# A decoder layer on eight cores: constants written by GpSimd, the first loads over two queues, and a rearranged first batch

## The chip, the cores and the metric

The kernel runs on the 8 cores of one Trainium2 chip. Each core works on 2 of the 16 batches with its own copy of the weights; nothing is exchanged between cores. The metric is the device time of the slowest core, in microseconds (us). Engines are named as in the profile: PE (TensorE, "PEld" its weight loads), DVE (VectorE), ACT (ScalarE), POOL (GpSimd), SP (SyncE, here only a DMA issuer). A name with a q (SPq, ACTq) is the engine's sequencer, which issues DMAs.

## The reference

```python
x = x + attn(layernorm(x), W_qkv, W_out, s)      # 32 query heads, 8 kv heads of 64, rope, masked band, sink in the softmax
x = x + xattn(layernorm(x), ctx, Wq, w_kc_q, w_kc_kv, W_qr, W_kr, Wo)   # latent attention, 16 heads
x = x + ffn(layernorm(x), router_w, norm_w, gate_w, up_w, down_w)        # 8 experts, 2 chosen per token
```

`x` is (16, 128, 256) in float32. In the self attention the mask removes the keys with `q >= k` and `q < k + 64`; rope turns only the first 16 of each 32 columns. The router breaks ties of its ranking with a strict triangle of 8 by 8.

## The kernel before, in words

Every engine has its own hand-written list of steps, and semaphores join them. The 128 tokens of a batch lie on the 128 partitions. What follows is the first batch's start, where the change is.

**Loads.** SP issues nearly all DMAs, in the order in which they stand: the tokens `X` of both batches (256 KB), the first chunk of the qkv weights in two column halves of 256 KB (`ld_first` is raised by the first half, `ld_stage[0]` by the second), chunk 1 (512 KB), the mask, the sink, chunks 2 to 5, then `wqr_sb`, `wkcq_sb` in two parts and more. ACT issues the identity `ident_sb` and the rope table `rope_sb` as its first two instructions. A chunk is what one projection reads: chunk 0 for `k`, 1 to 4 for `q0` to `q3`, 5 for `v`.

**The chain of the first batch.** DVE takes statistics of both batches (L843), then `xn = x - mean` (L850). PE turns `xn` with the identity (L409, `turn_norm(0)`), ACT copies it to `xn_whole` (L1234), and PE projects it chunk by chunk (L454, `project(0, ...)`; each projection is four matmul records, two for each column half of the chunk). Then each of `k`, `q0`, `q1`, ... goes through ACT (`take_plain`, L1255), DVE (`rotate`, L937, with `rope_sb`, and `add_rotated`, L948), a turn on PE (L409, `turn_qk`) and ACT (`take_qk`, L1261 and L1266) before `scores(n)` (L489) can use it. `peaks(n)` on DVE (L968) adds the mask and finds each row's peak, `exponentials(n)` on ACT (L1289) follows, POOL divides by the sums (L1488).

**Between them** ACT (L1229), POOL (L1516) and DVE (L914, `split`) make high and low halves of the chunks for the second batch. PE also folds weights of the cross attention; `fold_queries(0)` (L562) is the first such step and waits for `wqr_sb` and the first part of `wkcq_sb`. Two PSUM banks take the turns alternately; `TURNS` lists who comes when, and each turn waits until the one two places ahead of it has been read out.

**Order on PE**, as written: `turn_norm(0)`, `k`, `q0`, turn `k`, `q1`, turn `q0`, `scores(0)`, turn `q1`, `q2`, `q3`, `scores(1)`, turn `q2`, `turn_norm(1)`, `v`, `fold_queries(0)`.

```python
sp.dma_start(X[:], x.rearrange("b s d -> s b d")).then_inc(ld_x, 16)
for half in range(2):
    cols = slice(half * 512, (half + 1) * 512)
    sp.dma_start(landing(0)[0][:, cols], wqkv[:, 0, cols]).then_inc((ld_first, ld_stage[0])[half], 16)
```

## Time and profile before

| what | value |
|---|---|
| median of 3 runs | 144.24 us (143.12, 144.24, 146.45) |
| the profiled execution | 143.25 us |
| span of its slowest core (core 0) | 141.4 us |
| spans of the other seven cores | 138.6 to 139.6 us |
| PE busy on core 0 | 128.6 us, 91% |
| DVE, ACT, POOL busy | 98.3, 96.1, 64.7 us |

The span runs from a core's first instruction to its last; 1.85 us of the 143.25 lie around it. The profile lists for each group of instructions its busy time and what ended the idle time before it, and for each DMA the time from its issue to its landing, which includes what it waits for behind others. The eight cores run the same program, so a difference between them shows what the memory did to each.

### The profile page before, as it was taken

The numbers are of one execution on the slowest core, as the hardware profiler recorded it, in microseconds if no ns is written. First come the engines' busy times: TensorE is split into PE (matmuls) and PEld (weight loads), VectorE is DVE, ScalarE is ACT, GpSimd is POOL, SyncE is SP. The second block draws the span as 40 slices with busy tenths as digits, with TensorE's granted clock in tenths as the row PEclk, the third lists the DMA queues.
The fourth block names the chain that finished last, engine by engine and source line by source line (L and its number), as shares of the span: only waits on it lengthen the run. The fifth ranks groups of instructions, "written<-read, shape, count | busy, mean of one in ns | idle before, by whom it ended". The sixth has DMA issues, their size and how long they took to land.

```text
span 141.4 us, 2991 instructions; the slowest of 8 cores (138.6 to 141.4 us)
## 1 busy us (share of the span) xinstructions
PE 128.6 (91%) x942; PEld 95.4 (67%) x942; DVE 98.3 (70%) x428; ACT 96.1 (68%) x302; POOL 64.7 (46%) x87
## 2 busy tenths in 40 slices
PE   0179869999999999999999999999999999989992
PEld 0024354698769687786969696775979767778892
DVE  0727799998596965647699260884885969489771
ACT  4124647999969688879959799689475494634430
POOL 1002220424999774995959699913205040330000
DMA  5799999993089997999100000000000000000011
GB/s 118 143 276 314 289 234 249 216 359 137 0 264 223 292 374 251 265 290 367 63 5 0 0 5 0 0 2 0 5 2 0 0 0 0 5 2 0 0 39 39
DMA packets 5696, 17.07 MB, mean 121 GB/s; under 512 B 1488, under 2 KB 2384, under 8 KB 5200
## 3 DMA queue, kind: packets, MB, share of 16 engines
q1 hardware_dynamic: 5392, 16.77, 40.9%
q8 instruction: 8, 0.13, 0.4%
q10 hardware_dynamic: 288, 0.10, 0.3%
q14 instruction: 8, 0.07, 0.2%
HBM read 16.61 MB, written 0.26 MB: 119 GB/s over the span
## 4 chain that ended last, share of the span: by engine, by line
PE 79%; DVE 9%; DMA 5%; ACT 3%; issue 2%; SPq 0%; DVEq 0%; ACTq 0%
PE turn_ps L409 13%; PE score_ps L489 9%; PE proj_ps L454 8%; PE pv_ps L527 8%; PE y_ps L416 5%; PE y_ps L426 5%; PE y_ps L418 5%; DMA stage<-in_wqkv 5%; PE proj_ps L622 4%; PE proj_ps L416 3%; PE proj_ps L607 3%; PE proj_ps L562 3%; PE proj_ps L426 3%; PE proj_ps L585 2%; PE proj_ps L422 2%
## 5 line engine op out<-in xcount | busy, mean ns | idle before, releaser
L1289 ACT ACTIVATE probs<-probs,neg_peak 128x129 f32<-128x129 f32 (+1 forms) x96 | 37.3, 394 | 1.5 <-DVE neg_peak L968 1.4
L1488 POOL TENSOR_TENSOR probs<-probs,inv_sum 128x1024 f32<-128x1024 f32 (+2 forms) x16 | 23.0, 1446 | 25.3 <-DVE inv_sum L984 25.2
L1289 ACT ACTIVATION_READ_ACCUMULATOR probs<-probs,neg_peak 128x1 f32 x96 | 18.4, 192 | 0.0
L968 DVE CUSTOM_DVE_ANT_0 probs<-score_ps,mask_sb,probs 128x128 f32<-128x128 f32 x64 | 18.2, 346 | 0.0
L1509 POOL TENSOR_TENSOR big_w_lo<-stage,big_w_hi 128x256 fp32r<-128x256 f32 x24 | 16.8, 736 | 2.9 <-ACT big_w_hi L1229 2.9
L409 PE MATMUL turn_ps<-ident_sb,probs 128*128 128x128 f32 x112 | 16.2, 277 | 0.3 <-POOL probs L1528 0.2
L409 PEld LDWEIGHTS turn_ps<-ident_sb,probs 128*128 128x128 f32 x112 | 12.6, 141 | 5.1 <-issue 2.4
L454 PE MATMUL proj_ps<-stage,xn_whole 128*128 128x512 f32 x24 | 14.1, 736 | 1.5 <-DMA stage<-in_wqkv 1.5
L489 PE MATMUL score_ps<-k_t,q_t 64*128 64x128 f32 x192 | 13.9, 285 | 0.7 <-ACT q_t L1266 0.7
L489 PEld LDWEIGHTS score_ps<-k_t,q_t 64*128 64x128 f32 x192 | 11.6, 187 | 3.7 <-issue 2.0
L914 DVE TENSOR_TENSOR head_out_lo<-pv_ps,head_out_hi 128x512 fp32r<-128x512 f32 x12 | 8.2, 687 | 7.4 <-ACT head_out_hi L1309 7.4
L1229 ACT ACTIVATE big_w_hi<-stage 128x1024 fp32r<-128x1024 f32 x10 | 10.3, 1052 | 2.9 <-DMA stage<-in_wqkv 2.9
L1509 POOL TENSOR_TENSOR wout_lo<-stage,wout_hi 128x256 fp32r<-128x256 f32 x16 | 11.2, 732 | 2.0 <-ACT wout_hi L1229 2.0
L1309 ACT ACTIVATE head_out_hi<-pv_ps 128x512 fp32r<-128x512 f32 x12 | 7.1, 594 | 6.6 <-PE pv_ps L527 6.6
L454 PEld LDWEIGHTS proj_ps<-stage,xn_whole 128*128 128x128 f32 x24 | 5.1, 233 | 7.7 <-issue 6.4
L914 DVE TENSOR_TENSOR big_w_lo<-stage,big_w_hi 128x1024 fp32r<-128x1024 f32 x6 | 8.1, 1366 | 2.8 <-ACT big_w_hi L1229 2.8
L937 DVE SCALAR_TENSOR_TENSOR rot<-proj_ps,ln_also,rope_sb 128x256 f32<-128x256 f32 x16 | 7.0, 476 | 4.3 <-ACT roped L1255 4.3
L1498 POOL TENSOR_TENSOR roped<-rot 128x128 f32<-128x128 f32 x12 | 6.2, 541 | 7.1 <-DVE rot L937 7.1
L1303 ACT ACTIVATE probs_t<-turn_ps 128x512 f32<-128x512 f32 x11 | 6.6, 596 | 3.7 <-PE turn_ps L409 3.7
L416 PE MATMUL y_ps<-wout_hi,head_out_hi 128*128 128x256 f32 x32 | 8.6, 302 | 0.0
L527 PE MATMUL pv_ps<-probs_t,v_n 128*64 128x512 f32 x32 | 8.6, 614 | 0.0
L418 PE MATMUL y_ps<-wout_lo,head_out_hi 128*128 128x256 f32 x32 | 7.9, 279 | 0.0
(159 smaller groups left out, 298.1 us busy)
## 6 DMA issues: line engine op xcount, KB each, us to landing
stage<-in_experts SPq DMA_DIRECT2D x6, 512.0 KB, 12.8
stage<-in_wqkv SPq DMA_DIRECT2D x5, 512.0 KB, 9.4
stage<-in_wout SPq DMA_DIRECT2D x4, 512.0 KB, 11.1
wq_sb<-in_wq SPq DMA_DIRECT2D x2, 1024.0 KB, 6.8
wo_sb<-in_wo_t SPq DMA_DIRECT2D x1, 2048.0 KB, 15.4
wkcq_sb<-in_wkcq_t SPq DMA_DIRECT2D x2, 768.0 KB, 18.3
wqr_sb<-in_wqr_t SPq DMA_DIRECT2D x1, 768.0 KB, 14.3
stage<-in_wqkv SPq DMA_DIRECT2D x2, 256.0 KB, 7.1
```

Source lines behind the costliest of these rows:

```text
L409: return nc.tensor.transpose(dst, src, ident_sb[:])
L416: nc.tensor.matmul(ps, left[0], right[0], start=start and i == 0, stop=False)
L418: nc.tensor.matmul(ps, left[0], right[1], start=False, stop=False)
L426: last = nc.tensor.matmul(ps, left[1], right[0], start=False, stop=stop and i == len(pairs) - 1)
L454: last = nc.tensor.matmul(proj_bank("proj", b, seq)[:], xn_whole[:, c, :], chunk[:, c, :], start=c == 0, stop=c == DC - 1)
L489: last = nc.tensor.matmul(score_ps[j][:, m * P:(m + 1) * P], queries_of(n)[rows_j, m, :], k_t[b][rows_j, u, :], start=True, stop=True)
L527: last = nc.tensor.matmul(pv_ps[j * HD:(j + 1) * HD, :], values, probs_t[j][:], start=True, stop=True)
L914: return nc.vector.tensor_tensor(dst, whole, hi.bitcast(F32), ALU.subtract)
L968: last = nc.vector.tensor_tensor_reduce(out=rows[buf][:, h, 1:P + 1], in0=score_ps[half][:, i * P:(i + 1) * P], in1=(mask_sb if masked els ...
L1289: last = nc.scalar.activation(rows[buf][:, h, 0:count], rows[buf][:, h, 1:1 + count], ACT.Exp, bias=neg_peak[:, buf, h:h + 1], scale=-1.0, ...
L1488: last = nc.gpsimd.tensor_tensor(probs[n % 4][:, part, :], probs[n % 4][:, part, :], inv_sum[:, n % 4, part][:, :, None].to_broadcast([P, ...
L1509: last = nc.gpsimd.tensor_tensor(lo[:, cols], landing(k)[0][:, cols], hi[:, cols].bitcast(F32), ALU.subtract)
```

## The change

Four things are changed together.

1. POOL writes the identity, the mask and the triangle itself with `affine_select` on a tile of zeros; their three DMAs (64, 64 and 32 KB) are gone. The identity is POOL's first work after the zeros, `turn_norm(0)` now waits for it (`ident_made`), and `peaks(0)` for the mask and the triangle.
2. The tokens are loaded by batch: batch 0 by SP, batch 1 by ACT, each with its own semaphore. DVE now goes through statistics, mean and `xn` of batch 0 before it waits for batch 1. The first column half of chunk 0 stays with SP, the second half goes to ACT's queue. The rope table is issued by ACT after `take_tokens(0)`. The sink comes behind chunk 2.
3. On PE, `scores(0)` stands between the two halves of `q2`, which is ahead of the turn of `q1`, and `turn_norm(1)` is ahead of the turn of `q2` (in `TURNS`, ACT's list and PE's list).
4. On DVE, `peaks(0)` is ahead of `split(2)`, and `split(0)` no longer waits for the rope table.

```diff
-            sp.dma_start(X[:], x.rearrange("b s d -> s b d")).then_inc(ld_x, 16)
-            for half in range(2):
-                cols = slice(half * 512, (half + 1) * 512)
-                sp.dma_start(landing(0)[0][:, cols], wqkv[:, 0, cols]).then_inc((ld_first, ld_stage[0])[half], 16)
+            sp.dma_start(X[:, 0, :], x[0]).then_inc(ld_x[0], 16)
+            sp.dma_start(landing(0)[0][:, 0:512], wqkv[:, 0, 0:512]).then_inc(ld_first, 16)
             load_chunk(1, wqkv[:, 1])
-            sp.dma_start(mask_sb[:], mask).then_inc(ld_const, 16)
-            sp.dma_start(sink_sb[:], sink.partition_broadcast(P)).then_inc(ld_const, 16)
             load_chunk(2, wqkv[:, 2])
+            sp.dma_start(sink_sb[:], sink.partition_broadcast(P)).then_inc(ld_sink, 16)
...
-            nc.scalar.dma_start(ident_sb[:], ident).then_inc(ld_ident, 16)
-            nc.scalar.dma_start(rope_sb[:], rope).then_inc(ld_rope, 16)
+            nc.scalar.dma_start(X[:, 1, :], x[1]).then_inc(ld_x[1], 16)
+            cols = slice(512, 1024)
+            nc.scalar.dma_start(landing(0)[0][:, cols], wqkv[:, 0, cols]).then_inc(ld_stage[0], 16)
             act.wait_ge(zeroed, 1)
             nc.scalar.activation(table_keeper[:], no_mask[:, 0:1], ACT.Exp)
             take_tokens(0)
+            nc.scalar.dma_start(rope_sb[:], rope).then_inc(ld_rope, 16)
             split(0)
...
             nc.gpsimd.memset(no_mask[:], 0.0).then_inc(zeroed, 1)
-            pool.wait_ge(ld_const, 16 * 2)
+            pool.wait_ge(zeroed, 1)
+            nc.gpsimd.affine_select(out=ident_sb[:], in_=no_mask[:], pattern=[[1, P]], compare_op=ALU.not_equal,
+                                    fill=1.0, base=0, channel_multiplier=-1).then_inc(ident_made, 1)
+            constants()
+            pool.wait_ge(ld_sink, 16)
...
-            scores(0)
+            project(0, "q2", lambda: scores(0))
             turn_qk(0, "q1")
-            project(0, "q2")
             project(0, "q3")
             scores(1)
+            turn_norm(1)
             turn_qk(0, "q2")
-            turn_norm(1)
...
-            dve.wait_ge(ld_rope, 16)
-            split(0)
+            split(0)
+            dve.wait_ge(ld_rope, 16)
...
+            peaks(0)
             split(2)
-            dve.wait_ge(ld_const, 16 * 2)
-            peaks(0)
```

PE, from the last matmul of `q1` to the turn of `q1`, before (`stage3` is chunk 3, which `q2` reads; `roped1` is `q0`, `roped2` is `q1`):

```order
L409 MATMUL turn_ps0<-ident_sb,roped1 128x128 [waits xn_t_ready,roped_done]
L409 MATMUL turn_ps0<-ident_sb,roped1 128x128 x3
L489 MATMUL score_ps0<-k_t0,q_t0 128x128 [waits k_ready,q_ready]
L489 MATMUL score_ps1<-k_t0,q_t0 128x128
...
L409 MATMUL turn_ps1<-ident_sb,roped2 128x128 [waits k_ready,roped_done]
L409 MATMUL turn_ps1<-ident_sb,roped2 128x128 x3
L454 MATMUL proj_ps1<-stage3,xn_whole 128x512 [waits ld_stage3,xn_t_ready,rot_done]
L454 MATMUL proj_ps1<-stage3,xn_whole 128x512
```

The same place on PE in the changed kernel:

```order
L408 MATMUL turn_ps0<-ident_sb,roped1 128x128 [waits xn_t_ready,roped_done]
L408 MATMUL turn_ps0<-ident_sb,roped1 128x128 x3
L455 MATMUL proj_ps1<-stage3,xn_whole 128x512 [waits ld_stage3,xn_t_ready,rot_done]
L490 MATMUL score_ps0<-k_t0,q_t0 128x128 [waits k_ready,q_ready]
L490 MATMUL score_ps1<-k_t0,q_t0 128x128
...
L455 MATMUL proj_ps1<-stage3,xn_whole 128x512
L408 MATMUL turn_ps1<-ident_sb,roped2 128x128 [waits k_ready,roped_done]
L408 MATMUL turn_ps1<-ident_sb,roped2 128x128 x3
```

Half of `q2` moved ahead of `scores(0)` and half behind it, and both are ahead of the turn of `q1`.

DVE, from the sums that finish `q1` to the first peaks, before:

```order
L948 TENSOR_TENSOR roped2<-rot0 128x8x16 [waits rot_done]
L948 TENSOR_TENSOR roped2<-rot0 128x8x16
L914 TENSOR_TENSOR big_w_lo<-stage2,big_w_hi 128x1024 [waits w_hi]
L965 MEMSET gate_keeper 128x1 [waits scored,sink_ready,ld_const]
L968 ISA probs0,neg_peak<-score_ps0,mask_sb,probs0 128x128
```

The same place on DVE in the changed kernel:

```order
L946 TENSOR_TENSOR roped2<-rot0 128x8x16 [waits rot_done]
L946 TENSOR_TENSOR roped2<-rot0 128x8x16
L963 MEMSET gate_keeper 128x1 [waits sink_ready,scored,tri_made,mask_made]
L966 ISA probs0,neg_peak<-score_ps0,mask_sb,probs0 128x128
L966 ISA neg_peak 128x1
```

The low half of chunk 2 moved from ahead of the peaks to behind them.

POOL, from its first work on, before (the ISA row sets up the engine's code):

```order
L1546 MEMSET no_mask 128x128
L1520 ISA
L1520 TENSOR_SCALAR probs0<-sink_sb 128x4x2 [waits ld_const]
L1520 TENSOR_SCALAR probs1<-sink_sb 128x4x2
L1520 TENSOR_SCALAR probs2<-sink_sb 128x4x2
```

The same place on POOL in the changed kernel:

```order
L1557 MEMSET no_mask 128x128
L1559 ISA [waits zeroed]
L1559 AFFINE_SELECT ident_sb<-no_mask 128x128
L1548 AFFINE_SELECT mask_sb<-no_mask 128x128
L1551 AFFINE_SELECT mask_sb<-mask_sb 128x128 [waits mask_made]
L1553 AFFINE_SELECT tri_sb<-no_mask 128x64
L1520 TENSOR_SCALAR probs0<-sink_sb 128x4x2 [waits ld_sink]
```

Four selects stand where POOL waited for the sink, and they wait for nothing but the zeros.

## Rows read from the trace of the kernel before

**Rows 1.** All cores: span, mean granted TensorE clock.
```profile
core 0: 141.4 us, clock 1.000
...
core 1: 139.3 us, clock 1.000
...
core 5: 139.6 us, clock 1.000
```

**Rows 2.** Core 0 by stage: busy time (instructions), PEclk, DMA share, GB/s.
```profile
0.00:7.80 7.80, 0.67 (x3) 0.32 (x3) 3.42 (x18) 1.87 (x3) 0.39 (x5) 1.00 0.69 139
7.80:14.60 6.80, 6.80 (x10) 2.60 (x11) 2.81 (x7) 2.48 (x3) 0.87 (x4) 1.00 1.00 302
14.60:20.40 5.80, 3.94 (x28) 2.21 (x26) 5.21 (x10) 4.00 (x6) 2.08 (x2) 1.00 1.01 264
20.40:40.00 19.60, 19.56 (x166) 13.58 (x167) 17.19 (x73) 16.68 (x62) 8.87 (x11) 1.00 0.69 189
```

**Rows 3.** Timeline: first fold_queries on cores 0, 1, 5; start, us, what.
```profile
28.07 1.97 PE L562 MATMUL proj_ps<-wkcq_sb,wqr_sb 96*64 96x128 f32 x32
...
26.00 1.97 PE L562 MATMUL proj_ps<-wkcq_sb,wqr_sb 96*64 96x128 f32 x32
...
26.15 1.97 PE L562 MATMUL proj_ps<-wkcq_sb,wqr_sb 96*64 96x128 f32 x32 [0.33 <-DMA wkcq_sb<-in_wkcq_t]
```

**Rows 4.** Timeline of core 0, 0 to 14.6 us; bracket: idle before, releaser.
```profile
4.07 0.75 DVE L843 BATCH_NORM_STATS2 ln_st<-X 128x6 f32<-128x256 f32 x2 [4.07 <-DMA X<-in_x]
...
6.33 0.38 ACT L1234 ACTIVATE xn_whole<-turn_ps 128x256 f32<-128x256 f32 x1 [3.11 <-PE turn_ps L409]
...
7.79 6.78 PE L454 MATMUL proj_ps<-stage,xn_whole 128*128 128x512 f32 x8 [1.50 <-DMA stage<-in_wqkv]
...
9.62 0.50 PEld L454 LDWEIGHTS proj_ps<-stage,xn_whole 128*128 128x128 f32 x2 [1.35 <-DMA stage<-in_wqkv]
```

**Rows 5.** DMA issues of core 0: KB each, median us from issue to landing.
```profile
X<-in_x SPq DMA_DIRECT2D x1, 256.0 KB, 3.2
...
ident_sb<-in_ident ACTq DMA_DIRECT2D x1, 64.0 KB, 3.1
...
mask_sb<-in_mask SPq DMA_DIRECT2D x1, 64.0 KB, 7.0
...
rope_sb<-in_rope ACTq DMA_DIRECT2D x1, 32.0 KB, 6.7
```

**Rows 6.** Line L369 (two column halves): issues, landings on core 0, on core 1.
```profile
L369 SPq DMA_DIRECT2D stage<-in_wqkv x2: 432/448/463, 1.2 to 1.7; - x2
...
DMA to landing us min/median/max: 6.4/7.1/7.9
...
DMA to landing us min/median/max: 3.9/4.8/5.6
```

**Rows 7.** Timeline of core 1, 6 to 14 us.
```profile
6.81 5.55 PE L454 MATMUL proj_ps<-stage,xn_whole 128*128 128x512 f32 x8 [0.47 <-ACT xn_whole L1234]
...
10.74 0.83 POOL L1520 TENSOR_SCALAR probs<-sink_sb 128x8 f32<-128x8 f32 x4 [9.81 <-DMA sink_sb<-in_sink]
```

**Rows 8.** Core 5, first half of wkcq_sb (line L377): issue and landing.
```profile
L377 SPq DMA_DIRECT2D wkcq_sb<-in_wkcq_t x1: 708/708/708, 9.1 to 9.1; - x1
...
DMA to landing us min/median/max: 16.9/16.9/16.9
```

**Rows 9.** Timeline of core 0, 18 to 26 us.
```profile
18.73 1.16 PE L489 MATMUL score_ps<-k_t,q_t 64*128 64x128 f32 x16 [0.69 <-ACT q_t L1266]
...
20.31 1.21 DVE L914 TENSOR_TENSOR big_w_lo<-stage,big_w_hi 128x1024 fp32r<-128x1024 f32 x1
...
20.93 3.60 PE L454 MATMUL proj_ps<-stage,xn_whole 128*128 128x512 f32 x8
...
25.55 0.66 PE L409 MATMUL turn_ps<-ident_sb,roped 128*128 128x128 f32 x4
```

**Rows 10.** The page's costliest groups: GpSimd on 128x128, two inputs.
```profile
L1498 POOL TENSOR_TENSOR roped<-rot 128x128 f32<-128x128 f32 x12 | 6.2, 541 | 7.1 <-DVE rot L937 7.1
```

More of the change, by code:

```diff
@@ L183, in decoder_layer @@
         y_ps = bank("y_ps")
[L186 removed]
+        ld_x = [sem(f"ld_x{b}") for b in range(NB)]
+        ld_sink, ld_ctx = sem("ld_sink"), sem("ld_ctx")
+        ident_made, mask_made, tri_made = sem("ident_made"), sem("mask_made"), sem("tri_made")
         ld_rope = sem("ld_rope")
@@ L438, in turn_norm, with project @@
                 last.then_inc(ln_turned, 1)
-            def project(b, what):
+            def project(b, what, between=nothing):
                 seq = PROJ.index(what)
@@ L860, in first_norms @@
                 for b in range(NB):
+                    dve.wait_ge(ld_x[b], 16)
                     statistics(b, b)
-                dve.wait_ge(stats, NB)
-                for b in range(NB):
-                    last = nc.vector.bn_aggr(ln_mv[:, b, :], ln_st[:, b, :])
-                yield from then(last)
-                for b in range(NB):
+                    dve.wait_ge(stats, b + 1)
+                    yield from then(nc.vector.bn_aggr(ln_mv[:, b, :], ln_st[:, b, :]))
                     center_tokens(b, b)
```

25 lines of the change are left out of this document (18 added, 7 removed).

## Prediction

> **What bounds the kernel now.** I read the spans of the cores first [rows 1]: core 0 needs 141.4 us, cores 1 and 5 need 139.3 and 139.6. The metric is the slowest core, so the question is what core 0 suffered that the others did not. The table by stage [rows 2] says where PE, the busiest engine, is free: 7.13 of the first 7.8 us, none of 7.8 to 14.6, 1.86 of the 5.8 us to 20.4, and 0.04 of the 19.6 us behind that. From about 20 us on PE is full. The timeline of one step behind that point confirms it [rows 3]: `fold_queries(0)` starts at 28.07 on core 0, at 26.00 on core 1 and at 26.15 on core 5, and from there to the end it is 113.3, 113.3 and 113.45 us. The whole difference between the cores is made before 28 us, and **the span is the start of fold_queries(0) plus 113.4**. All the rest of the prediction is about that one start.
>
> What is late at the beginning is data. On core 0 `xn_whole` is ready at 6.71, but the first matmul of `k` waits to 7.79 for the first half of chunk 0, and its second half to 9.62 [rows 4]. Both halves were issued by 1.7 us and took 6.4 and 7.9 us; on core 1 they took 3.9 and 5.6 [rows 6], and there PE starts at 6.81, when the tokens let it [rows 7]. The first 7.8 us moved 139 GB/s, the next stage 302 [rows 2]. The eight matmuls of `k` and `q0` end at 14.57 on core 0 and at 12.36 on core 1: 2.21 us, which is the 2.07 between the two starts of the fold. 1.1 of it is the wait for the second half (9.62 against 6.81 + 1.7), the rest is PE's clock: on core 0 the eight took 6.78 us, 0.85 each, while eight of the same shape take 3.60 at 21 us [rows 9], twice the rate, the levels of 1.2 and 2.4 GHz (the granted clock column reads 1.00 in both). On core 1, where PE ran from 6.81 without a gap, the eight took 5.55, so its last ones were fast already [rows 7].
>
> A second limit is close behind. `fold_queries(0)` reads the first part of `wkcq_sb`, which on core 5 was issued at 9.1 and landed 16.9 later, at 26.0, and PE waited 0.33 us for it [rows 3, 8]. A PE that is earlier than that waits for the DMA queue instead.
>
> **The change part by part.**
>
> *Tokens by batch.* Now DVE starts at 4.07, does both statistics in 0.75 and more behind them, and `xn_whole` is there 2.64 us after it started [rows 4]. One batch alone saves half of the 0.75, and half of the aggregates. The landing of the tokens itself (3.2 us) can gain a little, since the identity's 64 KB no longer runs beside them [rows 5]; I take 0.2. `xn_whole` comes at 6.1, not 6.71. On core 0 this alone is worth nothing, since PE waits for weights there.
>
> *The halves of chunk 0 on two queues.* The second half is issued at 1.2 instead of 1.7 [rows 6]. Ahead of it and beside it go 96 KB less (identity and rope), 0.3 us at 302 GB/s [rows 2]. The first half now shares the DMA engines with the second. Bounds from the rows: both landed at 5.1 and 7.3 on the luckiest core, at 7.7 and 9.6 on core 0 (issue plus the time of rows 6). I take 6.5 to 7.5 for the first, 7.5 to 8.2 for the second on an unlucky core: the second is needed only 1.7 us behind the first. PE then runs from about 7.0 without a gap, takes the 5.55 us of core 1, and ends the eight at 12.5: **2.0 us earlier than core 0 now** (14.57), 0 to 0.5 earlier than the other cores.
>
> The Trainium skill speaks against this part: "DMA: Bandwidth & Descriptors", section "Issuing engines are not separate DMA queues", says that starting DMAs on several engines at once only saves the sequencer's time, as they interleave on the same 16 DMA engines. By that sentence the gain would be the 0.47 us of one issue, and half of the queue split would be undone by the first half's delay. It is a rival below.
>
> *Mask, sink, triangle.* The mask's 64 KB leave SP's queue ahead of chunk 2: 0.2 us at 302 GB/s. With the identity, 128 KB less lie ahead of `wkcq_sb`: 0.45 us at 264 to 302. This moves the second limit: 26.0 on core 5 becomes 25.55. POOL's four selects have no row. From below they cost a `memset` of the same tile, too short to matter; from above I take twice the two-input pass over 128x128, 0.54 us [rows 10], for each, so the identity is ready at about 2 and all of it by 6. The cover is large: the identity is needed near 5, the mask at 20, and POOL waited for the sink up to 10.74 anyway [rows 7]. Three DMA issues less on SP and none more on ACT's busy stretch matter to nobody. What the code of POOL adds ahead of its first select is a rival.
>
> *The rope table late.* ACT issues it behind the copy of `xn_whole`, at about 6. The issue (0.5 us) hides in ACT's wait for chunk 0. Landing: between 3.1 (the identity's, first in an empty queue) and 7.0 us (the mask's, behind bulk loads) after issue [rows 5], so between 9.1 and 13; its own was 6.7. Its 32 KB are alone in ACT's queue, so I lean to the lower half, 10 to 10.5. `rotate(0, "k")` wants it behind `k`, at about 10.9 (7.0 plus four slow matmuls of 0.85, plus ACT's copy). It just fits, with half a microsecond of cover; the price if it does not is one for one.
>
> *The new order on PE and DVE.* Before `scores(0)` PE waits 0.69 us for `q_t` [rows 9]. Half of `q2` (two matmuls, 0.9 us at 3.60 for eight) now fills this. PE then has 0.9 us less to do behind the turn of `q1`, and as `peaks(0)` is no longer behind the split of chunk 2 (1.21 us [rows 9]), `scores(1)` can come about 1.2 us earlier. But the turn of `q2` (25.55 on core 0) waits for DVE, whose sum of work to that point is the same: peaks, split, rotate in another order, and DVE was busy 5.21 of 5.8 us [rows 2]. So most of it is given back there, and I count **0.2**. The earlier `turn_norm(1)` fills part of the new gap and is needed later only.
>
> *Sum for core 0.* 28.07 - 2.0 - 0.2 = 25.9 by PE; by the DMA limit 25.6. The later one holds: 25.9. The other cores: 26.0 to 26.15 less 0.2 to 0.6, but not before 25.5. So all eight meet between 25.5 and 25.9, **the slowest at 25.8**, and the span is 25.8 + 113.4 = 139.2. With the 1.85 us around the span (143.25 - 141.4) this is 141.05, against 143.25 of the profiled execution: 2.2 less. The median of the runs shown is 144.24, 1.0 above that execution. Part of this scatter is what core 0 shows, luck in the first loads, which the change makes smaller; I carry half of it: **141.5 us**, 1.9% less.
>
> **The rivals.**
>
> *The two queues only interleave.* For it: both share the DMA engines, which show a share of 0.69 to 1.00 from the start [rows 2]; against it: the same engines move twice as much just afterwards. Then the second half lands 0.5 to 0.8 earlier and no more, PE stays slow for longer, the fold is at 28.07 - 0.8 - 0.2 = 27.1, the span 140.5, the time 142.3, with the half 142.8.
>
> *The rope table lands late.* At 13 instead of 10.9 everything behind `k` is 2 us later where the other data is in time; the fold of a lucky core goes to 27.4, the time to 142.6, with the half 143.1.
>
> *More than I count.* The start is freed of 160 KB in small packets, and if `wkcq_sb` and PE both come a microsecond earlier, the fold is at 24.6, the span 138.0, the time 139.85, with the rest 140.2.
>
> *The identity late (the one that ends slower).* Until now POOL did nothing but short fills of constants before 10.74 us [rows 7]; the trace can't say when it could have begun other work, only that it could by then. If its code has to be brought in first, the identity waits for that, and everything for the identity. From the first turn to the first matmul of `k` it is about 1.1 us (0.66 for a turn like the one of [rows 9], 0.38 for the copy [rows 4]); the eight matmuls take 5.55, and from their end to the fold core 1 has 13.64 us. With the identity at T the fold is at T + 1.1 + 5.55 + 13.64 - 0.2 = T + 20.1. Up to T = 5.8 nothing is lost. At T = 7 the fold is at 27.1, the time 142.3, with the half 142.8. The present core 0 is matched at T = 8.0, and from there on it is slower: at the trace's bound, 10.74, the fold is at 30.8, the span 144.2, the time 146.1, with the half 146.6.
>
> The Trainium skill has a rule of this kind: "GPSIMD Engine Reference", section "2.1 Instruction dispatch", says that the first call to a freshly loaded kernel pays about 6 us of code loading, with nothing to see in the profile. Counted from 0.9 us, where POOL's fill of zeros ends, this gives an estimate of T = 7.2 and 142.5 (143.0 with the half): most of the gain gone. No row here shows this load, since the wait for the sink covers it.
>
> **How the numbers follow.** The forecast's own case has 0.45; more than I count 0.12; interleaving only 0.18; rope late 0.10; identity between 6 and 8 us 0.09; later than that 0.06. A change under 2%, 2.9 us of 144.24, can't be told from none. Faster by more needs less than 141.36: about 0.4 of the forecast's case (0.18), nearly all of the larger gain (0.11) and a tenth of the middle ones, 0.34 in all. Slower by more needs 147.1, which only a very late identity or rope gives: 0.04, and 0.05 with what I don't see. Same: 0.61. The range leaves out a little of the larger gain and of the late identity: 139.8 to 144.0.
>
> **What would show it.** Right: spans of all cores within about 1 us, fold start at 25.5 to 25.9, the eight matmuls as one run without a wait for `in_wqkv`, ending near 12.5, a wait for `wkcq_sb` ahead of `fold_queries(0)` on several cores, PE idle ahead of the turn of `q2`. Wrong: the first turn released by the identity, or `rot` of `k` released by `rope_sb`, or a core whose second half of chunk 0 still lands behind 9. The weakest step is the landing of the two halves, which I bounded and did not derive; next is the rope table's.

## The result, and the profile after

The changed kernel takes 148.38 us (median of 4 runs, 147.42 to 160.08) against 143.84 us for the kernel before in the same call; the ratio is 1.027 [1.0145, 1.0395]. Forecast were 141.5 us and a range up to 144.0. Run again in a later call it was 144.70 against 142.96 us, ratio 1.0174 [1.0125, 1.0224]. It is slower; whether by more than 2%, the intervals leave open. (The medians are of all executions, while the ratios leave out those in which the cores of a die ran at a clock of 0.83, 158 to 160 us, and those that stand over 1.5% above the same kernel's fastest or have one die over 1% above the other at a lower clock.)

The cores of the profiled execution (148.45 us), to be read against [rows 1]:

```profile
core 2: 141.4 us, clock 0.999
...
core 4: 146.7 us, clock 0.977
```

The page of the slowest core, 4: the span in 40 slices of 3.67 us, and the chain that ended last.

```profile
PE   0185099999999999999999999999999999989992
...
PEclk9999956999999999999999999999999999999999
...
PE turn_ps L408 13%; PE score_ps L490 8%; PE pv_ps L528 8%; DMA rope_sb<-in_rope 7%; PE y_ps L415 5%; PE y_ps L425 5%; PE y_ps L417 5%; PE proj_ps L455 4%; PE proj_ps L623 4%; PE proj_ps L415 3%; PE proj_ps L608 3%; PE proj_ps L563 3%; PE proj_ps L425 3%; PE proj_ps L586 2%; DMA X<-in_x 2%; PE proj_ps L421 2%
```

A load of 32 KB stands in the chain with 7%, PE has a hole in the fifth slice, and right behind the hole its granted clock is at half. In microseconds, core 4 by the stages of [rows 2]:

```profile
7.80:14.60 6.80, 5.15 (x8) 2.03 (x8) 1.91 (x6) 2.95 (x4) 0.83 (x4) 1.00 0.94 270
14.60:20.40 5.80, 1.81 (x6) 1.29 (x7) 3.20 (x8) 0.65 (x2) 0.90 (x1) 0.76 1.03 230
20.40:40.00 19.60, 19.28 (x140) 12.41 (x140) 16.10 (x73) 14.98 (x51) 4.23 (x6) 0.90 0.77 189
```

PE worked 1.81 of the 5.8 us of the second row (3.94 before), at clock 0.76, and the third still reads 0.90. The timeline of PE on core 4 (answering to [rows 3, 4, 7, 9]), and of core 2 below it, the one core with the full clock:

```profile
7.79 5.16 PE L455 MATMUL proj_ps<-stage,xn_whole 128*128 128x512 f32 x8 [1.63 <-DMA stage<-in_wqkv]
18.59 1.12 PE L408 MATMUL turn_ps<-ident_sb,roped 128*128 128x128 f32 x4 [5.64 <-DVE roped L946]
19.50 3.62 PE L455 MATMUL proj_ps<-stage,xn_whole 128*128 128x512 f32 x4
...
33.52 1.97 PE L563 MATMUL proj_ps<-wkcq_sb,wqr_sb 96*64 96x128 f32 x32
...
15.98 0.66 PE L408 MATMUL turn_ps<-ident_sb,roped 128*128 128x128 f32 x4 [2.48 <-DVE roped L946]
16.47 1.88 PE L455 MATMUL proj_ps<-stage,xn_whole 128*128 128x512 f32 x4
...
28.03 1.97 PE L563 MATMUL proj_ps<-wkcq_sb,wqr_sb 96*64 96x128 f32 x32
```

What PE waited for is in the timelines of ScalarE's queue and of VectorE on core 4:

```profile
6.21 0.34 ACTq L1362 DMA_DIRECT2D rope_sb<-in_rope  x1
...
17.13 0.88 DVE L935 SCALAR_TENSOR_TENSOR rot<-proj_ps,ln_rs,rope_sb 128x256 f32<-128x256 f32 x2 [6.65 <-DMA rope_sb<-in_rope]
```

and its landing in the DMA issues of core 4 (KB each, us from issue to landing), with the rows that answer to [rows 5, 6]:

```profile
stage<-in_wqkv ACTq DMA_DIRECT2D x1, 256.0 KB, 6.9
stage<-in_wqkv SPq DMA_DIRECT2D x1, 256.0 KB, 6.4
...
rope_sb<-in_rope ACTq DMA_DIRECT2D x1, 32.0 KB, 10.9
sink_sb<-in_sink SPq DMA_DIRECT2D x1, 16.0 KB, 9.3
```

The whole loss of core 4 is in these rows. PE ended the eight matmuls of `k` and `q0` at 12.95, where the forecast had 12.5. It waited 5.64 us for the rotated `k`, which waited for the rope table, landed at 17.1. From that turn to `fold_queries(0)` core 2 took 12.05 us, core 4 took 14.93: the turn of `k` 1.12 instead of 0.66, `q1` 3.62 instead of 1.88. 12.95 + 5.64 + 12.05 + 2.88 = 33.52, and the span is 113.2 behind it, as before. On the eight cores the table landed at 14.4 to 17.1, 8.9 to 10.9 after its issue, and the stretch took 12.05 on core 2 and 13.4 to 15.0 on the seven others.

The eight matmuls themselves ended at 11.6 to 13.9 on the eight cores, against 12.4 to 14.6 in the kernel before. The latest is core 6:

```profile
7.11 6.75 PE L455 MATMUL proj_ps<-stage,xn_whole 128*128 128x512 f32 x8 [1.10 <-DMA stage<-in_wqkv]
```

GpSimd's constants on core 4 (beside [rows 10]) and the weights of the fold on core 5 [rows 8]:

```profile
1.22 0.29 POOL L1559 TENSOR_SCALAR_AFFINE_SELECT ident_sb<-no_mask 128x128 f32<-128x128 f32 x1 [0.24 <-POOL no_mask L1557]
...
2.07 0.29 POOL L1553 TENSOR_SCALAR_AFFINE_SELECT tri_sb<-no_mask 128x64 f32<-128x64 f32 x1
```

```profile
L376 SPq DMA_DIRECT2D wkcq_sb<-in_wkcq_t x1: 1064/1064/1064, 7.1 to 7.1; - x1
...
DMA to landing us min/median/max: 18.8/18.8/18.8
```

All four selects are done by 2.4 us on every core. On core 5 the weights land at 25.9, as before, though SP issues them 2.0 us earlier; on the eight cores they land at 25.5 to 29.6, against 25.0 to 26.0 before.

### The profile page after: what moved, and what is told of

Its sections match the earlier page's. It is cut to its first block, busy times and chain, and to the rows that moved or that the text cites. A ratio compares the mean times of both kernels' runs of the same rounds, so it can differ in the third digit from the quotient of the medians.

```text
span 146.7 us, 2998 instructions; the slowest of 8 cores (141.4 to 146.7 us)
## 1 busy us (share of the span) xinstructions
PE 129.9 (89%) x942; PEld 96.5 (66%) x942; DVE 97.8 (67%) x428; ACT 95.9 (65%) x302; POOL 65.6 (45%) x91
## 4 chain that ended last, share of the span: by engine, by line
PE 74%; DVE 10%; DMA 10%; ACT 2%; issue 2%; DVEq 0%; ACTq 0%
PE turn_ps L408 13%; PE score_ps L490 8%; PE pv_ps L528 8%; DMA rope_sb<-in_rope 7%; PE y_ps L415 5%; PE y_ps L425 5%; PE y_ps L417 5%; PE proj_ps L455 4%; PE proj_ps L623 4%; PE proj_ps L415 3%; PE proj_ps L608 3%; PE proj_ps L563 3%; PE proj_ps L425 3%; PE proj_ps L586 2%; DMA X<-in_x 2%; PE proj_ps L421 2%
## 5 line engine op out<-in xcount | busy, mean ns | idle before, releaser
L1509 POOL TENSOR_TENSOR big_w_lo<-stage,big_w_hi 128x256 fp32r<-128x256 f32 x24 | 16.7, 729 | 2.9 <-ACT big_w_hi L1227 2.9
L455 PE MATMUL proj_ps<-stage,xn_whole 128*128 128x512 f32 x24 | 15.0, 759 | 1.6 <-DMA stage<-in_wqkv 1.6
L490 PEld LDWEIGHTS score_ps<-k_t,q_t 64*128 64x128 f32 x192 | 11.6, 187 | 3.8 <-issue 2.0
L490 PE MATMUL score_ps<-k_t,q_t 64*128 64x128 f32 x192 | 13.9, 285 | 0.0
L1509 POOL TENSOR_TENSOR wout_lo<-stage,wout_hi 128x256 fp32r<-128x256 f32 x16 | 12.2, 794 | 1.8 <-ACT wout_hi L1227 1.8
L408 PE MATMUL turn_ps<-ident_sb,roped 128*128 128x128 f32 x40 | 7.3, 311 | 6.3 <-DVE roped L946 6.0
L408 PEld LDWEIGHTS turn_ps<-ident_sb,roped 128*128 128x128 f32 x40 | 5.1, 157 | 10.5 <-DVE roped L946 7.0
L1498 POOL TENSOR_TENSOR roped<-rot 128x128 f32<-128x128 f32 x12 | 5.2, 457 | 8.8 <-DVE rot L935 8.8
```

What stands on the lines that cost most here:

```text
L408: return nc.tensor.transpose(dst, src, ident_sb[:])
L455: last = nc.tensor.matmul(proj_bank("proj", b, seq)[:], xn_whole[:, c, :], chunk[:, c, :], start=c == 0, stop=c == DC - 1)
L490: last = nc.tensor.matmul(score_ps[j][:, m * P:(m + 1) * P], queries_of(n)[rows_j, m, :], k_t[b][rows_j, u, :], start=True, stop=True)
L1509: last = nc.gpsimd.tensor_tensor(lo[:, cols], landing(k)[0][:, cols], hi[:, cols].bitcast(F32), ALU.subtract)
```

## The experiments

Each call shares the runs of the kernel before, on one chip; kernels of different calls, mostly on different chips, are compared by their ratios. Such a comparison is loose: the changed kernel alone had 1.027 in one call and 1.0174 in another.

**Rope table early.** The changed kernel, with this:

```diff
             nc.scalar.dma_start(landing(0)[0][:, cols], wqkv[:, 0, cols]).then_inc(ld_stage[0], 16)
+            nc.scalar.dma_start(rope_sb[:], rope).then_inc(ld_rope, 16)
...
             take_tokens(0)
-            nc.scalar.dma_start(rope_sb[:], rope).then_inc(ld_rope, 16)
```

> The changed kernel with one line moved: ACT issues the rope table as its third DMA, right behind the second half of chunk 0, instead of behind the copy of xn_whole. Theory R (the rope table alone): it was issued at 6.2 us, landed 10.9 us later, and DVE waited 6.65 us for it on the slowest core. Issued at 1.7 it lands by 8, before k is projected (11.2); the rest of the change then gives what I had predicted, fold_queries(0) at 25.5 to 26.5, the span 139 to 140, the time 141 to 142, ratio to the kernel before 0.98 to 0.99. Theory L (the loads themselves are later): wkcq_sb landed at 27.4 to 29.6 in the changed kernel against 25.1 to 26.0 before, so fold_queries(0) can't start before 27.4 to 29.6 wherever the rope table is: 143 to 145, ratio 0.99 to 1.01, and PE waits for wkcq_sb.

Measured: 145.99 us, ratio 1.0166 [1.0104, 1.0229], above what either theory gave. The table landed at 8.7 to 10.4, nobody waited for it, and seven cores had spans of 137.9 to 139.6, as the forecast wanted of all. (The kernel before has seven such cores too, 138.6 to 139.6.) Core 4 had 143.8 at a clock of 0.975. PE on core 4, then on core 5:

```profile
27.31 3.68 PE L563 MATMUL proj_ps<-wkcq_sb,wqr_sb 96*64 96x128 f32 x32 [2.44 <-DMA wkcq_sb<-in_wkcq_t]
...
25.96 1.97 PE L563 MATMUL proj_ps<-wkcq_sb,wqr_sb 96*64 96x128 f32 x32 [1.02 <-DMA wkcq_sb<-in_wkcq_t]
```

Core 4 waited 2.44 us for the fold's weights, and the same 32 matmuls then took 3.68 us for 1.97. Its span is 116.5 behind the fold, not 113.4. In all four executions the slowest core had such a clock (0.974 to 0.988). So the rope table is one cause, and in the profiled execution a second hides behind it: a PE that is early waits for the next load and pays twice.

**Rope table late alone**, in the kernel before (the same line, moved behind `take_tokens(0)`).

> The kernel before with only the rope table's issue moved behind the copy of xn_whole. Theory R: the table is issued at about 6.7 and lands 9 to 11 us later, at 15.5 to 17.5, rotate of k waits 4 to 6 us for it, PE slows down meanwhile; fold_queries(0) at 30 to 33, time 147 to 149, ratio 1.02 to 1.04. Theory L: the loss comes from the split of the loads, which is not here; the table then costs at most what the waiting for it is on top, 1 to 2 us, ratio 1.00 to 1.015.

Measured: 150.13 us, ratio 1.0435 [1.0346, 1.0524], a little above the expected 147 to 149. VectorE on core 0, then PE:

```profile
15.32 1.23 DVE L914 TENSOR_TENSOR big_w_lo<-stage,big_w_hi 128x1024 fp32r<-128x1024 f32 x1 [6.84 <-DMA rope_sb<-in_rope]
...
17.92 0.86 PE L409 MATMUL turn_ps<-ident_sb,roped 128*128 128x128 f32 x4 [4.53 <-DVE roped L948]
```

The table alone costs at least as much as the whole change did in its two calls (1.027, 1.0174); in the old program VectorE takes it before it splits chunk 0, so that this waits too.

**The bulk held back.** The changed kernel, with SP waiting for the rope table ahead of chunk 3:

```diff
             sp.dma_start(sink_sb[:], sink.partition_broadcast(P)).then_inc(ld_sink, 16)
+            sp.wait_ge(ld_rope, 16)
             for k in range(3, NPROJ):
```

> The changed kernel, but SP waits for the rope table's landing before it issues chunk 3 and everything behind it. This asks why the table took 9 to 11 us although its queue was empty. Theory Q (it stands behind what SP has issued by then, 2 MB and more): with only chunks 1 and 2 and the sink ahead of it, it lands 4 to 6 us after its issue, at 10 to 12, and rotate of k waits 0 to 1 us; the later chunks come 4 to 6 us late, so the whole is not fast (144 to 148). Theory S (small packets or ACT's queue are slow by themselves when the DMA engines are busy): it still lands 8 us or more after its issue.

Measured: 145.64 us, ratio 1.0174 [1.0107, 1.024]. Core 0, the rope table's issue and landing, then those of the sink, SP's last issue ahead of it:

```profile
L1363 ACTq DMA_DIRECT2D rope_sb<-in_rope x1: 334/334/334, 5.5 to 5.5; - x1
...
DMA to landing us min/median/max: 6.3/6.3/6.3
...
L372 SPq DMA_DIRECT2D sink_sb<-in_sink x1: 747/747/747, 2.6 to 2.6; - x1
...
DMA to landing us min/median/max: 9.3/9.3/9.3
```

11.8 and 11.9: issued 2.9 us apart on two queues, they land together. It is so on all eight cores (10.4 to 11.8, within 0.2 of the sink). With the 1.6 MB of chunks 3 to 5 not issued ahead, the table lands 5.1 to 6.3 us after its issue instead of 8.9 to 10.9. So its own queue does not spare it the traffic of the other one. It is not behind all of it either. On core 4 of the changed kernel chunks 3 and 4 were issued at 3.4 and 4.1, ahead of the table at 6.2:

```profile
L363 SPq DMA_DIRECT2D stage<-in_wqkv x2: 691/714/738, 3.4 to 4.1; - x2
...
DMA to landing us min/median/max: 13.3/14.3/15.3
```

Chunk 3 landed at 16.7 and chunk 4 at 19.4, the table between them at 17.1; chunk 5 and `wqr_sb`, also issued before it, landed at 22.9 and 25.8. The time of the experiment gains little, as the fold's weights are now late (28.1 to 28.9 on the even cores).

**Old order of the instructions**, with the rope table early (PE, ScalarE, VectorE in the order of the kernel before):

```diff
-            project(0, "q2", lambda: scores(0))
+            scores(0)
             turn_qk(0, "q1")
+            project(0, "q2")
             project(0, "q3")
```

> The first experiment's kernel (rope table early) with the old order on PE, ACT and DVE: scores(0) ahead of the turn of q1, q2 behind it, turn_norm(1) behind the turn of q2, peaks(0) behind the split of chunk 2. So only constants by GpSimd and the spread loads are left. By my prediction the new order is worth 0.2 us: this comes out 0 to 0.4 slower than the first experiment, a difference of ratios of 0.000 to 0.003. The rival: PE has 0.9 us less to do behind the turn of q1 and this is kept: 0.9 to 1.2 us slower than the first experiment, 0.006 to 0.008.

Measured: 143.37 us, ratio 0.9992 [0.9954, 1.003]. Of 10 executions 4 had a slowest core with a clock of 0.976 to 0.988, where the new order had 4 of 4. This kernel's ratio leaves out two of its four (146.07 and 146.08 us), the first experiment's leaves out none, so the 1.7% between the two ratios is not the price of the order alone; it also counts how often a core lost its clock, and 4 of 10 against 4 of 4 does not settle that. Where no core waits, the forecast's 0.2 us is there. From the turn of `k` to the fold, core 1 in the new order (first experiment), then core 2 in the old one:

```profile
13.63 0.66 PE L408 MATMUL turn_ps<-ident_sb,roped 128*128 128x128 f32 x4 [0.36 <-DVE roped L946]
...
25.68 1.97 PE L563 MATMUL proj_ps<-wkcq_sb,wqr_sb 96*64 96x128 f32 x32
...
12.79 0.60 PE L408 MATMUL turn_ps<-ident_sb,roped 128*128 128x128 f32 x4
...
25.05 1.97 PE L563 MATMUL proj_ps<-wkcq_sb,wqr_sb 96*64 96x128 f32 x32
```

12.05 us against 12.26.

**Constants alone**, in the kernel before (selects of GpSimd for the identity, mask and triangle; all other loads as before).

> This kernel is the one before with the constants alone changed: identity, mask and triangle come from GpSimd's selects, their three loads are gone; X, both halves and the rope table are issued as before, by SP and ScalarE, and the instruction order is the old one. If the constants cost nothing and the loads they free (128 KB less ahead of the low halves of the fold's weights) only help, the time is 0 to 0.5 us below the kernel before: ratio 0.996 to 1.000, rope table landed by 7 to 8 us, first turn at no later time than before. If the selects on GpSimd stand in the way of something (a port shared with VectorE, or the zeros that they wait for), VectorE's first normalisation or TensorE's first transpose starts later by 1 us or more and the ratio is 1.007 or above. If the loss of the changed kernel came from the constants at all, this one shows it; the theory that the rope table's late landing is the loss expects none of it here.

Measured: 142.68 us, ratio 1.0 [0.9952, 1.0047]. The rope table landed at 3.6 to 4.0, the fold's weights (the first part of `wkcq_sb`) at 24.6 to 26.5 (25.0 to 26.0 before). The constants cost nothing, and the 128 KB saved are worth nothing that the interval of 0.5% would show.

**One queue for both halves**, otherwise the first experiment:

```diff
+            sp.dma_start(landing(0)[0][:, 512:1024], wqkv[:, 0, 512:1024]).then_inc(ld_stage[0], 16)
...
-            nc.scalar.dma_start(landing(0)[0][:, cols], wqkv[:, 0, cols]).then_inc(ld_stage[0], 16)
```

> This is the changed kernel with the rope table issued third on ScalarE's queue (as in the first experiment) and with the second column half of the first chunk issued by SP behind the first half, as before the change. Its time is to be set beside that experiment's 145.99 us. If the split of the halves over two queues is worth what the prediction gave it (2 us on the core where the second half came last), the second group of four matmuls of the first projection starts later on the even cores, and the first pass of the fold with it, so the cores with no wait for the fold's weights get longer by up to 2 us, and the slowest time stays at 145 to 147. If instead the second issuing queue is what spreads the landing of the fold's weights over the cores (24.2 to 27.2 us in the first experiment, 25.1 to 26.0 in the kernel before), the spread shrinks to under 1.5 us, no core waits over 1 us at the fold, none loses its clock there, and the time falls to 142.5 to 144 us, ratio 0.99 to 1.003.

Measured: 143.39 us, ratio 1.0124 [1.0041, 1.0208]. PE of core 0, the slowest at 141.0:

```profile
9.85 5.12 PE L456 MATMUL proj_ps<-stage,xn_whole 128*128 128x512 f32 x6 [1.86 <-DMA stage<-in_wqkv]
...
27.66 1.97 PE L564 MATMUL proj_ps<-wkcq_sb,wqr_sb 96*64 96x128 f32 x32
```

The late second half is back (landed 9.8; 8.1 on core 0 of the changed kernel), and the fold with it at 27.66. So the split does take this wait away. But it also delays the first half. On this chip, over eight cores each, the first half landed at 6.3 us in the mean here and at 7.2 in the kernel of the next experiment, which has the split; the second at 8.7 and 7.9. That kernel's slowest core, 4:

```profile
8.20 6.15 PE L455 MATMUL proj_ps<-stage,xn_whole 128*128 128x512 f32 x8 [2.63 <-DMA stage<-in_wqkv]
```

The eight matmuls of the slowest core ended at 14.65 (constants alone) and 14.98 (here) with one queue, at 14.35 and 14.15 (the two kernels of the next experiment) with two: the split is worth 0.3 to 0.8 us there, not 2. The weights of the fold spread over 24.0 to 26.4, less than with the split (23.9 to 27.2); neither reading of the expectation held alone.

**The fold behind other work.** The first experiment's kernel and, second, the old-order kernel, each with:

```diff
-            fold_queries(0)
             scores(2)
             turn_qk(0, "q3")
+            fold_queries(0)
```

> This is the first experiment's kernel (rope table third on ScalarE's queue, the new order of the instructions) with TensorE's first pass of the fold moved behind the scores of batch 2 and the turn of the fourth query tile, 1.8 us of work that stood behind it. If the slowest core of the first experiment (fold at 27.3 us after a wait of 2.4 us for the fold's weights, then at half rate) is set by that wait and by the clock that TensorE loses in it, the wait is now at most 0.7 us, no core has a granted clock under 0.99, and the slowest core is the others' length: span 138.5 to 140.5, time 140.5 to 142.5 us, ratio 0.98 to 0.995 of the kernel before against 1.017 for the first experiment. If the weights' landing alone counts and the clock is lost for another reason, the time falls by at most the 1.8 us moved, to 144 to 145.5. If what stands behind the fold's second pass is fixed by the second part of the weights or by the ffn stage, nothing moves: 145.5 to 146.5.

> The same move of the fold's first pass, in the kernel with GpSimd's constants, the tokens and the halves on two queues, the rope table third on ScalarE's queue, and the old order of the other instructions (143.37 us, ratio 0.999). That kernel also had cores that waited 1.8 and 2.4 us for the fold's weights, one of them at a granted clock of 0.976 after it. If waiting and clock loss at that place are what hides the gain of the loads, this one is 140.5 to 142.3 us, ratio 0.98 to 0.993, with the first pass of the fold at 26.5 to 28 us and the span 111.6 us behind it instead of 113.3. If the slowest core is set elsewhere, 142.8 to 144, ratio 0.995 to 1.005.

Measured: 143.02 us, 1.0058 [1.0023, 1.0092], and 143.46, 1.0115 [1.0047, 1.0184]. In the new order the longest wait for the fold's weights in the profiled execution is 0.37 us, no core of 10 executions has a clock under 0.997, and 1.0166 (on the other chip) is down to 1.0058: the wait and the clock go together. The expected 140.5 to 142.5 us did not come, as the other cores pay: every core now waits about 0.8 us for `peaks` ahead of `scores(2)`, the fold starts at 27.6 to 29.4 and the span is 111.7 to 113.4 behind it, the 113.4 on the slowest core, which waits another 1.52 us for `rot` at 36.5. In the old order the move shows no gain.

**Rope table behind ScalarE's table load**, meant for an issue at 3.3 us.

> The changed kernel with the rope table issued by ScalarE before its first statistics work instead of behind the centred tokens of batch 0, at about 3.3 us instead of 5.5. If its landing follows the bytes that SP has issued by then, it lands when the transfer that SP issues at the same time does (SP's sink row or chunk 3, issued 2.6 to 3.4 us, landed 11 to 15 us), that is 11 to 14 us after the start, 8 to 10 us after its issue. VectorE then waits 0 to 3 us for it, the first turn of k ends its wait at 13 to 15.5 us, and the time lies between the first experiment's and the changed kernel's: 146 to 147.5 us. If the landing is the queue's own (a first packet 3 to 5 us after the issue, as the prediction's bounds had it), it lands by 10.3 and the time is that of the first experiment, 145.5 to 146.5, with no wait of VectorE.

Measured: the queue issued it at once, so it answers nothing on the landing. ScalarE and its queue on core 4:

```profile
1.72 1.28 ACT L1360 ACT_TABLE_LOAD   x1 [1.72 <-PEq L1644]
1.78 0.39 ACTq L1361 DMA_DIRECT2D rope_sb<-in_rope  x1
```

It is the first experiment again, on another chip: 1.0021 [0.9939, 1.0103] by the runs that the ratio takes. Its executions fall apart: three at 142.0 to 142.8 us with every clock at 0.997 or more, four at 144.2 to 146.5, three of those with a core at 0.974 to 0.988. So an early PE is no loss by itself, and three of the four slower executions have a core that lost its clock; the fourth (144.24) has not.

**PE kept busy in the wait.** The changed kernel, rope table as late as ever:

```diff
             project(0, "q0")
+            keep_busy(24)
             turn_qk(0, "k")
```

> The changed kernel with 24 matmuls of zeros by zeros (128 columns each, into a bank that is free then) put on TensorE between the projection of q0 and the turn of k, where it waits 2.5 to 5.8 us for the rope table; the rope table is as late as in the changed kernel. They fill some 3 to 5 us of the wait. If part of the loss is that TensorE comes out of the wait at half rate (turn of k 1.12 us for 0.66, the four matmuls of q1 3.62 for 1.88, the turn of q0 1.06 for 0.60 on core 4), these three are back at 0.66, 1.88 and 0.60, worth 2.66 us there, no core has a clock under 0.99, and the time is 145 to 146.5 us, ratio 1.010 to 1.020 of before against 1.027. If the wait for the rope table alone sets the loss and the slow matmuls are covered by VectorE's next rotations, the time stays at 147.5 to 149.

Measured: 146.53 us, ratio 1.0332 [1.0262, 1.0401]: slower than the kernel before by about as much as the changed kernel is, but not for the same reason. PE of core 0:

```profile
13.27 5.52 PE L698 MATMUL y_ps<-no_mask 128*128 128x128 f32 x48
18.62 0.60 PE L408 MATMUL turn_ps<-ident_sb,roped 128*128 128x128 f32 x4
19.06 1.88 PE L455 MATMUL proj_ps<-stage,xn_whole 128*128 128x512 f32 x4
...
30.62 1.64 PE L563 MATMUL proj_ps<-wkcq_sb,wqr_sb 96*64 96x128 f32 x26
```

The filling ran 5.5 us, longer than the wait. The turn of `k` stands at 18.62, where the changed kernel's core 4 had it at 18.59, and now all runs at the full rate: 12.0 us to the fold and a span of 143.8 instead of 146.7. Every core of every execution has clock 1.00. The loss of clock is worth 2.9 us here, with the wait ending at the same time.

**Old order, both halves on SP**, with the early rope table, and **the fold moved in the kernel before**:

> GpSimd's constants, batch 1's tokens and the rope table on ScalarE's queue, both halves of the first chunk on SP's, and the old order of the instructions. The new order cost 1.7% between two kernels that differ in it alone; with one issuing queue for the bulk the landing of the fold's weights spreads less (23.9 to 26.5 us). If both hold together, the cores with the late half have their first pass of the fold at 26.5 to 27.7, the others at 24.5 to 26, and the time is 141.2 to 142.8 us, ratio 0.985 to 0.998. If the core whose second half lands late sets the end as in the kernel before, it is 142.8 to 143.8, ratio 0.997 to 1.004.

> The kernel before with the first pass of the fold behind the scores of batch 2 and the turn of the fourth query tile, nothing else. In the kernel before one core of the profiled run waited 0.33 us for the fold's weights and the others not at all. If the move itself costs nothing, the time is unchanged (ratio 0.997 to 1.003), and what it takes off where cores wait is all gain. If it has a price of its own (the turn of the fourth query tile waits for its rotation, or the projection of batch 1 comes later), the time is 143.8 to 145, ratio 1.004 to 1.012, as the move in the old-order kernel gave 1.0115 against 0.999; then waiting for the weights was not what hid that kernel's gain.

Measured: 143.56 us, 1.0109 [0.9972, 1.0245], and 143.72 us, 1.0104 [1.0005, 1.0203]. The first tells nothing against 1.0124 for the same loads in the new order, so what the new order costs in time is not settled. The second says that the move costs about 1% where nothing waits, though its interval reaches down to nothing.

**A shorter filling**, `keep_busy(10)`.

> The changed kernel with 10 matmuls of zeros (as in the kernel with 24, where 24 took 5.52 us, so 2.3 us here) on TensorE in the wait ahead of the turn of k; the wait was 2.5 to 5.8 us, so they delay nothing. From the turn of k to the first pass of the fold the changed kernel took 12.0 us on the core with the full clock (core 2) and 13.4 to 15.0 us on the others; the kernel with 24 took 12.0 on every core. If the loss is the wait plus the clock lost in it, the stretch is 12.0 to 13.5 us here, the clock 0.986 or more on every core, the first pass of the fold starts at 28 to 31 us and the time is 143.8 to 146 us, ratio 1.005 to 1.02. If the clock loss costs nothing beyond what later waits would take anyway, the time is that of the changed kernel, 147.4 to 148.5.

Measured: 144.14 us, ratio 1.0115 [1.0054, 1.0175], clocks of 0.998 or more throughout, 12.0 to 12.1 us from the turn to the fold on all cores, all as the first reading wanted.

**Rope table when the tokens are there.** The changed kernel, with a wait of ScalarE for batch 0's tokens and the issue behind it.

> The changed kernel with the rope table issued by ScalarE as soon as batch 0's tokens have landed, at about 4.1 us, instead of behind the centred and turned tokens at 5.3 to 6.2. If its landing follows the bytes that SP has issued before it, it lies between the two points known (issued 1.8, landed 9.3 to 10.5; issued 5.3 to 6.2, landed 13 to 17): 11.5 to 13.5 us, 7.5 to 9.5 us after its issue, and VectorE waits 0.5 to 2.5 us for it. The time is then 144 to 146 us, ratio 1.005 to 1.02. If the landing has to do with what ScalarE did before the issue (its table load at 1.7 us) and not with the bytes, it lands 8 to 11 us after its issue all the same, at 12 to 15 us, and the time is 146 to 147.5.

Measured: 143.42 us, ratio 1.0061 [1.0014, 1.0109], a little under the expected 144 to 146 us. Issued at 3.3 to 4.0, it landed at 11.6 to 14.3. With the others the curve is: issue at 0.8, landing 3.6 to 4.0; 1.2, 4.9 to 8.2; 1.7 or 1.8, 8.5 to 11.3; 3.3 to 4.0, 11.6 to 14.3; 5.1 to 6.2, 13.2 to 17.1. So the time from issue to landing grows from 3 us to 7 to 10 us within the first microsecond, while the first 1.3 MB are issued, and then hardly more (7.7 to 10.9 at the end), though SP goes on issuing a chunk of 0.5 MB every 0.5 to 1.0 us.

**A filling ahead of the fold**, `keep_busy(3)` in the old-order kernel.

> GpSimd's constants, tokens and halves on two queues, the rope table third on ScalarE's queue, the old order, and 3 matmuls of zeros (0.7 us by the 0.23 us of one) ahead of the first pass of the fold. Without them this kernel had ratio 0.999, a wait for the fold's weights of up to 2.35 us on its slowest core, and in 4 of 10 runs a slowest core with a clock of 0.976 to 0.988. If what is idle there is shortened enough for the clock to hold, the slowest core is at 139.5 to 141.5 and the time 141.3 to 143.2 us, ratio 0.985 to 0.998. If the 0.7 us only adds to the cores that do not wait, while the waiting cores' clock falls all the same, it is 143.2 to 144.2, ratio 0.998 to 1.006.

Measured: 143.24 us, ratio 1.0035 [0.9995, 1.0075]; 3 of 10 executions still had a core at 0.977 to 0.987. No gain. In the profiled one this core lost its clock at 18.66, ahead of the turn of `q1` and far from the filling, after an idle time of 1.51 us.

**The changed kernel and the shorter filling on one chip.**

> The changed kernel itself once more, on the same chip and beside the same runs of the kernel before as the next one. If both causes (the wait for the rope table, and the clock lost in it) are as read so far, its ratio is 1.018 to 1.035 again, with clocks of 0.974 to 0.988 on most cores, and 1.4 to 3 us more between the turn of k and the first pass of the fold on those than on a core at the full clock (12.0 us).

> The changed kernel with 10 matmuls of zeros in TensorE's wait for the rope table, once more, beside the changed kernel on one chip. If the clock's share of the loss is real it is 2 to 3 us (1.3 to 2% of the time) below the changed kernel of this call, with no core under a clock of 0.99 and the rope table landing at the same times. If the difference seen between two chips came from the rope table landing earlier on the one, both kernels are within 1 us of each other here.

Measured: 144.70 us, 1.0174 [1.0125, 1.0224], and 144.41 us, 1.0119 [1.0053, 1.0184]. The changed kernel alone, core 0 and core 2:

```profile
15.58 1.11 PE L408 MATMUL turn_ps<-ident_sb,roped 128*128 128x128 f32 x4 [2.56 <-DVE roped L946]
16.49 3.03 PE L455 MATMUL proj_ps<-stage,xn_whole 128*128 128x512 f32 x4
...
29.20 1.97 PE L563 MATMUL proj_ps<-wkcq_sb,wqr_sb 96*64 96x128 f32 x32
...
15.49 0.66 PE L408 MATMUL turn_ps<-ident_sb,roped 128*128 128x128 f32 x4 [2.42 <-DVE roped L946]
15.98 1.88 PE L455 MATMUL proj_ps<-stage,xn_whole 128*128 128x512 f32 x4
...
27.55 1.97 PE L563 MATMUL proj_ps<-wkcq_sb,wqr_sb 96*64 96x128 f32 x32
```

Two cores of one execution leave their wait within 0.1 us of each other, one at half rate, one at full, and are 1.65 us apart at the fold and 1.5 in their spans (142.3, 140.8). The table landed at 13.6 to 14.1 on this chip, so most waits were short, only two cores of this execution lost their clock, and the loss was smaller. With the filling, cores 4 and 6:

```profile
17.14 0.66 PE L408 MATMUL turn_ps<-ident_sb,roped 128*128 128x128 f32 x4 [1.29 <-DVE roped L947]
...
16.22 0.78 PE L408 MATMUL turn_ps<-ident_sb,roped 128*128 128x128 f32 x4 [2.30 <-DVE roped L947]
16.80 3.49 PE L455 MATMUL proj_ps<-stage,xn_whole 128*128 128x512 f32 x4
```

Core 6, whose halves come early, is through with its filling early, idles 2.30 us behind it and loses the clock all the same; in 3 of 6 executions some core has a clock of 0.987 or 0.988, and the ratio leaves two of these out. The two kernels are 0.3 us apart and the intervals overlap: the expected 2 to 3 us did not come. That the lost clock costs 1.3 to 3.1 us on a core that loses it is shown; how much of the kernel's time it is depends on how long the wait is, and on this chip it can't be told from nothing.

No version beat the kernel before: the best stand level with it (constants alone 1.0, the old-order kernel 0.9992).

## Why the prediction was wrong

**The step that failed** is the rope table's landing: "between 3.1 ... and 7.0 us ... after issue", "alone in ACT's queue, so I lean to the lower half". Measured are 7.7 to 10.9 us wherever SP issued on, and the landing at 13.2 to 17.1 instead of 10 to 10.5. The upper bound was the mask's row, a load that SP issued at 2.7 us; by 6 us SP had issued four chunks more. Rows of the kernel before for loads issued later showed more: the fold's weights [rows 8], which took 16.9, and the sink, a load even smaller than the table, on core 0:

```profile
sink_sb<-in_sink SPq DMA_DIRECT2D x1, 16.0 KB, 8.6
```

It was issued at 3.1 us. It was the nearest row for a small load sent late, and 6.0 + 8.6 = 14.6 would have been within a microsecond of what core 0 measured (15.5). The sentence from the Trainium skill, "DMA: Bandwidth & Descriptors", section "Issuing engines are not separate DMA queues", was weighed for the halves and not for the table: it says that all these loads run on the same 16 DMA engines, whoever started them. The held-back bulk shows this case agreeing: a table on one queue and the last load of the other landed at 11.8 and 11.9.

**The second failed step** is the price of the wait, "one for one". The rival with the late table had 143.1 us; the mechanism happened and both sizes were short: the landing (13 against up to 17.1) and the 1.3 to 3.1 us by which PE comes slow out of a long wait. The forecast read the two rates of PE at the start, and did not ask of a new wait at which rate it ends.

**The third is the size of the gain**, the 2.0 us of the halves, the largest term of the sum. What was seen rightly: the second half comes earlier and is no longer waited for (both halves are in by 8.1 on core 0). What was missed: the first half comes later for it (5.4 to 8.0 us in the changed kernel, up to 8.7 with the same split in other runs, against the forecast's 6.5 to 7.5), and the slowest of eight cores takes the latest one. The eight matmuls ended at 13.9 on that core instead of 12.5, 0.7 earlier than before, and on one chip the split was worth 0.3 to 0.8 us there. This is the size of the rival *The two queues only interleave* (0.5 to 0.8), so that rival is not out; it holds for the table too. Hence no version was faster: even without the late table and without a lost clock, three executions took 142.0 to 142.8 us, no less than the kernel before beside them (141.0 to 143.1 in the executions of its ratio). The forecast took core 0's late halves for luck which the change makes smaller; it did not.

**The second limit** was mis-sized: 128 KB less gave no 0.45 us; the fold's weights landed at 23.1 to 29.6 in the kernels with two queues, against 25.0 to 26.0 before, and the slowest core takes the latest of eight. Why they scatter more is not shown.

**What held.** The order's 0.2 is there on cores that wait for nothing (12.05 us for 12.26). In the time it can't be seen: where the fold's weights are late, a PE that comes earlier only waits longer for them. **Span = fold + 113.4** held within 0.3 us on nearly every core that kept its clock, in each profiled kernel that has the fold at its old place; five cores took 0.5 to 0.9 more. **The identity** was never late: made at 1.5 us, 0.29 for a select where twice 0.54 was the bound. The Trainium skill's 6 us for code loading ("GPSIMD Engine Reference", section "2.1 Instruction dispatch") would have it at 7.2; the trace does not show such a load here, and that rival is out.

## What to carry to other kernels

Bound the landing of a load that is moved back by the rows of loads, small ones too, that were issued into the same traffic, on whatever queue, not by its size or by its own queue: here an issue 4 to 5 us later became a landing 7 to 10 us later. Price a new wait of TensorE with the rate at which it ends: most of the long waits here ended at half the rate, for 1.3 to 3.1 us on top. And before bringing an engine forward, read on all cores when its next load lands; where that spreads, the slowest core gets none of the gain.

## What was not expected of the hardware

- How little separates a kept clock from a lost one. Idle times of PE after 12 us in the profiled executions, and what followed: from 1.0 to 1.9 us, full rate in all cases but one (1.51, half rate, 1.2 for 2.4 GHz); 2.42 and 2.48, full rate; 2.30, 2.35, 2.44, 2.56, 2.67, 3.01 and those above it, half rate for a while. Not always at once: after 3.92, 4.01 and 4.11 the turn of `k` still ran at the full rate, and the fall came within the next four matmuls.
- A lost clock shows in a core's mean in steps: 0.986 to 0.988 for 1.3 to 1.7 us lost, 0.974 to 0.977 for 2.6 to 3.1.
- The same program's rope table landed at 14.4 to 17.1 us in one profiled execution and at 13.6 to 14.1 in that of a later call, and its ratio was 1.027 and 1.017.
